# A macaron block's prologue: one queue for the large loads, the second group's norm on ScalarE, masks ahead of the evacuations

## What was changed

The three loads of `w_qkv` move from ScalarE's queue to SyncE's: two behind the second group's rows, one behind the constants. On ScalarE the turned weights' evacuations change places with relu and tanh, the norm of group 1's rows (`y[0]`) is done by ScalarE with VectorE's scale and bias, and the third part of the weights is scaled later. On TensorE the transposes of the weights stand earlier for two parts and later for the third, and z's transposes stand ahead of `folded_vo`. On VectorE the casts of the constants move behind two of the low halves of the folds, and the mix of group 1 ahead of the other two. In the first, short slot (s = -1) ScalarE writes the masks ahead of the evacuations of the heads.

```diff
@@ -136,6 +136,7 @@
         s_ident, s_const, s_ffn_weights, s_mu, s_gam, s_wgates, s_wout = (
             sem(n) for n in ("s_ident", "s_const", "s_ffn_weights", "s_mu", "s_gam", "s_wgates", "s_wout"))
         s_wqkv = [sem(n) for n in ("s_wq", "s_wk", "s_wv")]
+        s_norm1 = sem("s_norm1")
         s_load0, s_load1, s_loadrest = (sem(n) for n in ("s_load0", "s_load1", "s_loadrest"))
         s_pad, s_scaled, s_wg, s_tr, s_trc = (sem(n) for n in ("s_pad", "s_scaled", "s_wg", "s_tr", "s_trc"))
         s_fold, s_foldhi, s_foldlo, s_foldvo = (sem(n) for n in ("s_fold", "s_foldhi", "s_foldlo", "s_foldvo"))
@@ -183,13 +184,20 @@
 
         @block.sync
         def _(sp):
+            def weights_in(part):
+                c = slice(1024 * part, 1024 * part + 1024)
+                sp.dma_start(wqkv_st[:, c], w_qkv[:, c]).then_inc(s_wqkv[part], 16)
+
             sp.dma_start(x[:, 0:TILES, :], x_tiles[:, 0:TILES, :]).then_inc(s_load0, 16)
             sp.dma_start(cst[:, 0:128], consts[:, 0:128]).then_inc(s_ident, 16)
             sp.dma_start(ffn_st[:, 1, :], w_k).then_inc(s_ffn_weights, 16)
             sp.dma_start(ffn_st[:, 0, :], w_r).then_inc(s_ffn_weights, 16)
             sp.dma_start(ffn_st[:, 2, :], w_v).then_inc(s_ffn_weights, 16)
             sp.dma_start(x[:, TILES:2 * TILES, :], x_tiles[:, TILES:2 * TILES, :]).then_inc(s_load1, 16)
+            weights_in(0)
+            weights_in(1)
             sp.dma_start(cst[:, 128:], consts[:, 128:]).then_inc(s_const, 16)
+            weights_in(2)
             sp.dma_start(wout_st, w_out.rearrange("(j p) c -> p j c", p=128)).then_inc(s_wout, 16)
             sp.dma_start(x[:, 2 * TILES:, :], x_tiles[:, 2 * TILES:, :]).then_inc(s_loadrest, 16)
 
@@ -315,20 +323,20 @@
                 i.then_inc(s_tr, 1)
                 holder[7] = (s_trc, 1)
                 turn(6, y[0], s_yTp[0], 1, s_y[0], s_yT[0])
+                transposed_weights(0)
                 ffn_k(7, 0, 0)
                 ffn_r(6, 0, 0)
-                transposed_weights(0)
+                transposed_weights(1)
                 ffn_v(7, 0, 0)
-                transposed_weights(1)
-                transposed_weights(2)
                 pe.wait_ge(s_trc, 5)
                 folded_qk(0)
                 folded_qk(1)
                 turn(6, y[0], s_yTp[0], 2, s_y[0], s_yT[0])
+                transposed_weights(2)
+                turn(7, z, s_zTp, 1, s_z, s_zT)
                 pe.wait_ge(s_trc, 7)
                 pe.wait_ge(s_wout, 16)
                 folded_vo(0, (4, 5))
-                turn(7, z, s_zTp, 1, s_z, s_zT)
                 pe.wait_ge(s_zsplit, 1)
                 for h in range(HEADS):
                     if h % 8 == 0:
@@ -467,9 +475,6 @@
             act.dma_start(gam[:, :], gamma.rearrange("(p a) -> p a", a=1)).then_inc(s_gam, 16)
             act.dma_start(mu[:, 0:1], mu_r.rearrange("(p a) -> p a", a=1)).then_inc(s_mu, 16)
             act.dma_start(mu[:, 1:2], mu_k.rearrange("(p a) -> p a", a=1)).then_inc(s_mu, 16)
-            for part in range(3):
-                act.dma_start(wqkv_st[:, 1024 * part:1024 * part + 1024], w_qkv[:, 1024 * part:1024 * part + 1024]
-                              ).then_inc(s_wqkv[part], 16)
             act.dma_start(wg[:, :], w_gates).then_inc(s_wgates, 16)
             act.dma_start(gate_bias[:, :], b_gates.rearrange("(a h) -> a h", a=1).to_broadcast([128, HEADS])
                           ).then_inc(s_wgates, 16)
@@ -531,18 +536,25 @@
                 turned(6, 0, 0)
                 act.wait_ge(s_gam, 16)
                 scaled_weights(0)
-                relu(7, 0, 0)
                 scaled_weights(1)
-                tanh(6, 0, 0)
                 weights_out(0)
                 weights_out(1)
-                scaled_weights(2)
-                for b in range(2, 6):
-                    weights_out(b)
+                relu(7, 0, 0)
+                tanh(6, 0, 0)
+                weights_out(2)
+                weights_out(3)
+                act.wait_ge(s_norm1, 1)
+                for i in range(TILES):
+                    op = act.activation(y[0][:, i:i + 1, :], x[:, TILES + i:TILES + i + 1, :], ACT.Identity,
+                                        scale=nscale[:, TILES + i:TILES + i + 1], bias=nbias[:, TILES + i:TILES + i + 1])
+                op.then_inc(s_y[0], 1)
                 folded_out(0)
                 act.wait_ge(s_mix[0], 1)
                 turned(6, 0, 1)
+                scaled_weights(2)
                 folded_out(1)
+                weights_out(4)
+                weights_out(5)
                 turned_z(7, 0)
                 folded_vo_out(0, (4, 5))
                 for h in range(HEADS):
@@ -571,6 +583,14 @@
                                             bias=nbias[:, c:c + 1])
                     op.then_inc(done, 1)
 
+                def masks(q):
+                    act.wait_ge(s_exp, 2 * (QUADS * g + q) + 4)
+                    for i in range(2):
+                        op = act.activation(S[:, i, :].rearrange("p (h n) -> p h n", n=WINDOW),
+                                            keys_seen[:, 1 - q % 2, i, :].unsqueeze(1).to_broadcast(
+                                                [128, HEADS, WINDOW]), ACT.Copy)
+                    op.then_inc(s_mask, 1)
+
                 for q in quads:
                     quad = QUADS * g + q
                     if q == 2 and group(s + 2):
@@ -586,6 +606,8 @@
                         for i in range(2):
                             act.wait_ge(s_shift, 2 * quad + 3 + i)
                             act.activation(P[(q + 1) % 2][:, i, :], S[:, i, :], ACT.Exp).then_inc(s_exp, 1)
+                    if s < 0:
+                        masks(q)
                     ahead, heads = heads_of(s, q)
                     for j, h in enumerate(heads):
                         query_out(2 + j, g + ahead, h)
@@ -599,13 +621,8 @@
                         turned(WORK_BANK[3, "T2"], 1, g - 1)
                     if q == 3 and group(s + 3):
                         relu(WORK_BANK[3, "k1"], 0, g + 3)
-                    if scored(s, q) and scored(s, q + 1):
-                        act.wait_ge(s_exp, 2 * quad + 4)
-                        for i in range(2):
-                            op = act.activation(S[:, i, :].rearrange("p (h n) -> p h n", n=WINDOW),
-                                                keys_seen[:, 1 - q % 2, i, :].unsqueeze(1).to_broadcast(
-                                                    [128, HEADS, WINDOW]), ACT.Copy)
-                        op.then_inc(s_mask, 1)
+                    if s >= 0 and scored(s, q) and scored(s, q + 1):
+                        masks(q)
                     if group(s):
                         act.wait_ge(s_u, quad + 1)
                         for b in range(4):
@@ -720,6 +737,10 @@
                     op = yield from chain
                     yield from link(op)
 
+                def signal(chain, done):
+                    op = yield from chain
+                    op.then_inc(done, 1)
+
                 def add(gg):
                     dve.wait_ge(s_gv[0], gg + 1)
                     rows = x[:, TILES * gg:TILES * gg + TILES, :]
@@ -742,21 +763,17 @@
                 dve.wait_ge(s_load1, 16)
                 together(link(moments(1, 1, range(TILES))))
                 together(link(aggregates(1)))
-                second = linked(scale_and_bias(4, 8))
-                for _ in range(4):
-                    next(second)
+                second = scale_and_bias(4, 8)
                 dve.wait_ge(s_yT[0], 1)
                 dve.tensor_tensor(xk[0][:, :].rearrange("p (b n) -> p b n", b=2), yT[0][:, :, 1:],
                                   yT[0][:, :, 0:SEQ], ALU.subtract).then_inc(s_diff[0], 1)
                 dve.wait_ge(s_mu, 32)
                 mix(0, 0)
-                together(second)
+                for _ in range(7):
+                    next(second)
                 dve.wait_ge(s_relu[0], 1)
                 dve.tensor_tensor(kact[0][:, :], kact[0][:, :], kact[0][:, :], ALU.mult).then_inc(s_kact[0], 1)
-                dve.wait_ge(s_const, 16)
-                dve.tensor_copy(eye_bf[:, :], cst[:, C_EYE:C_EYE + 32])
-                dve.tensor_copy(mask_bf[:, :, :], cst[:, C_MASK:C_MASK + 256].rearrange("p (k n) -> p k n", k=2))
-                dve.tensor_copy(blocks_r[:, :], cst[:, C_BLOCK:C_BLOCK + 128])
+                together(signal(second, s_norm1))
                 gated(7, 0, 0)
                 add(0)
 
@@ -766,14 +783,16 @@
                 together(link(aggregates(2)))
                 together(linked(scale_and_bias(8, 12)))
                 normalised(2, z, 0, s_z)
-                dve.wait_ge(s_yTp[0], 1)
-                normalised(1, y[0], 1, s_y[0])
                 fold_low(0)
                 fold_low(1)
+                dve.wait_ge(s_const, 16)
+                dve.tensor_copy(eye_bf[:, :], cst[:, C_EYE:C_EYE + 32])
```

(4 more changed lines are left out.)

## The program it belongs to

```python
def reference(x, gamma, W_qkv, W_gates, b_gates, W_out, W_r, W_k, W_v, mu_r, mu_k):   # x: (32, 256, 128), float32
    x = x + 0.5 * ffn(layernorm(x), W_r, W_k, W_v, mu_r, mu_k)
    x = x + attention(layernorm(x), gamma, W_qkv, W_gates, b_gates, W_out)
    x = x + 0.5 * ffn(layernorm(x), W_r, W_k, W_v, mu_r, mu_k)
    return x

def ffn(x, ...):
    x_prev = concatenate([zeros, x[:, :-1, :]], axis=1)
    xr, xk = mu_r * x + (1 - mu_r) * x_prev, mu_k * x + (1 - mu_k) * x_prev
    return sigmoid(xr @ W_r.T) * (square(relu(xk @ W_k.T)) @ W_v.T)

def attention(x, ...):                      # 16 heads of 64, windows of 32 tokens
    xn = rms_norm(x) * gamma
    q, k, v = split(xn @ W_qkv)             # each query sees its own window and the one before, causally
    out = softmax(mask(q @ k.T / 8)) @ v
    return (out * sigmoid(xn @ W_gates + b_gates)) @ W_out
```

## The kernel as it stood

| | before |
|---|---|
| time, median of 3 | 891.49 us |
| profiled execution: time, span | 891.55 us, 889.7 us |
| busy: TensorE, VectorE, ScalarE, GpSimd | 828.1, 718.2, 608.6, 102.4 us |
| mean granted clock of TensorE | 0.982 |
| TensorE busy, 0 to 10, 10 to 20, 20 to 30, 30 to 40 us | 0.00, 4.46, 6.61, 7.62 us |
| TensorE busy, 40 to 50, 50 to 60, 60 to 70, 70 to 80 us | 10.00, 9.47, 6.67, 9.05 us |
| granted clock in the same eight stretches | 1.00, 1.00, 1.00, 0.83, 1.00, 1.00, 0.83, 0.83 |
| TensorE busy in 200 to 800 us | 593.81 us of 600 |
| moved by DMA, 0 to 10, 10 to 20, 20 to 30 us | 205, 301, 181 GB/s |
| the last load of x (3 MB): issued, time to landing | 6.78 us, 21.1 us |

### Profiler output for the unedited kernel

One profiled execution on the slowest core, in us unless ns is written; L12 is line 12 of the kernel. 1 busy time (PEld: TensorE's weight loads), 2 busy tenths in 40 slices (PEclk: granted clock), 3 DMA queues, 4 the chain that ended last, 5 costly groups with the idle time before them and its releaser, 6 DMA issues.

```text
span 889.7 us, 17185 instructions
## 1 busy us (share of the span) xinstructions
PE 828.1 (93%) x6557; PEld 593.6 (67%) x6557; DVE 718.2 (81%) x2090; ACT 608.6 (68%) x1164; POOL 102.4 (12%) x96
## 2 busy tenths in 40 slices
PE   3788999999999999999999999999999999998873
PEld 2555766677767766776677767776777767765552
DVE  4677888888879888888888888888987888878842
ACT  2565768777786868677786868768686876757431
POOL 0000010111111111011111111111111111010102
PEclk9998999999999999999999999999999999999986
DMA  9200000000000000000000000000000000000000
GB/s 257 75 24 1 1 25 1 25 13 24 9 28 2 13 25 13 25 13 25 1 13 25 13 25 13 24 14 24 2 13 25 13 24 14 24 14 1 13 1 24
DMA packets 19169, 20.28 MB, mean 23 GB/s; under 512 B 1936, under 2 KB 13200, under 8 KB 19088
## 3 DMA queue, kind: packets, MB, share of 16 engines
q1 hardware_dynamic: 17936, 17.59, 6.3%
q10 hardware_dynamic: 1152, 1.59, 0.6%
HBM read 6.86 MB, written 4.19 MB: 12 GB/s over the span
## 4 chain that ended last, share of the span: by engine, by line
PE 54%; DVE 31%; ACT 10%; issue 2%; DMA 1%; POOL 0%; SPq 0%; POOLq 0%; DVEq 0%
PE ps L446 13%; PE ps L397 10%; PE ps L420 5%; DVE P L887 4%; PE ps L242 4%; ACT P_hi L584 4%; DVE m_half L846 4%; ACT t L502 4%; PE ps L235 4%; PE ps L265 3%; PE ps L267 3%; PE ps L266 3%; DVE shift_rows L855 3%; DVE d_half L865 2%; PE ps L426 2%
## 5 line engine op out<-in xcount | busy, mean ns | idle before, releaser
L446 PEld LDWEIGHTS ps<-fold_vo,U 128*128 128x128 f32 x2048 | 241.2, 194 | 7.0 <-ACT U L612 3.8
L446 PE MATMUL ps<-fold_vo,U 128*128 128x128 f32 x2048 | 243.0, 278 | 2.4 <-ACT U L612 2.2
L584 ACT ACTIVATE P_hi<-P 128x1024 f16<-128x1024 f32 x64 | 67.7, 1058 | 171.8 <-DVE P L887 171.8
L502 ACT ACTIVATE t<-ps 128x512 f32<-128x512 f32 x256 | 145.0, 603 | 12.0 <-PE ps L267 3.4
L612 ACT ACTIVATE U<-ps 128x512 f32<-128x512 f32 x256 | 132.4, 617 | 15.3 <-PE ps L426 15.3
L846 DVE TRANSPOSE_TENSOR_REDUCE m_half<-ps 128x16 f32<-128x512 f32 x128 | 89.5, 710 | 55.4 <-PE ps L397 49.1
L397 PE MATMUL ps<-t,zT 128*32 128x512 f32 x1024 | 124.7, 605 | 2.8 <-ACT ps L605 2.8
L898 DVE TENSOR_TENSOR P_lo<-P,P_hi 128x1024 f16<-128x1024 f32 x64 | 78.0, 1219 | 39.6 <-ACT P_hi L584 39.6
L265 PE MATMUL ps<-zT_hi,fold_qk_lo 128*128 128x512 f32 x256 | 101.3, 396 | 1.9 <-DVE zT_lo L702 1.9
L267 PE MATMUL ps<-zT_hi,fold_qk_hi 128*128 128x512 f32 x256 | 100.9, 394 | 0.0
L266 PE MATMUL ps<-zT_lo,fold_qk_hi 128*128 128x512 f32 x256 | 100.4, 392 | 0.0
(11 more groups left out here) (98 smaller groups left out, 1203.5 us busy)
## 6 DMA issues: line engine op xcount, KB each, us to landing
z_own<-z_parts SPq DMA_DIRECT2D x16, 256.0 KB, 2.3
out_dram<-x SPq DMA_DIRECT2D x16, 256.0 KB, 2.3
z_prev<-z_parts SPq DMA_DIRECT2D x16, 192.0 KB, 2.5
t<-in_L_attn_W_qkv_dram ACTq DMA_DIRECT2D x3, 512.0 KB, 8.0
z_prev<-z_parts SPq DMA_DIRECT2D x16, 48.0 KB, 2.1
x<-in_L_attn_x_dram SPq DMA_DIRECT2D x2, 256.0 KB, 6.6
t<-in_L_attn_W_out_dram SPq DMA_DIRECT2D x1, 512.0 KB, 9.7
cst<-in_constants_dram SPq DMA_DIRECT2D x1, 280.0 KB, 10.1
```

The source lines that it names most:

```text
L446: op = mm(work(q, "out")[:, 0:128], U[:, h, :, :].rearrange("p b q -> p (b q)"), fold_vo[:, h, :], start=(h == 0), stop=(h == HEADS - 1))
L502: act.activation(t[gg % 2][:, h, :], ps[:, bank, :], ACT.Copy).then_inc(s_tev, 1)
L584: act.activation(P_hi[:, :, :], P[q % 2][:, :, :], ACT.Copy).then_inc(s_phi, 1)
```

## A guess before measuring

TensorE bounds the kernel past 80 us; ahead of that a chain of waits through loads, VectorE and short TensorE work does. Terms of 9.6 us there and 2.2 us for masks sum to 11.8 us: 879.5 us, range 875 to 885.5.

## Measured

Change in run time: -1.2%.

The changed kernel took 880.27 us (median of four executions, 879.58 to 882.86) against 891.86 us before: ratio 0.9876, 95% interval 0.9842 to 0.991. Measured again in six more executions beside the kernel before, it took 883.9 us against 891.42 us: ratio 0.9911, interval 0.9895 to 0.9928. Over all ten it is 883.2 us. The forecast, 879.5 us in a range of 875 to 885.5, holds both.

The account below looks back on a forecast made before the run.

Parts of the forecast that it names:

- The steady part passes a shift through: Past 80 us: TensorE is busy nearly throughout at a fixed pace, so an earlier start reaches the end whole.
- The loads: Second group's rows: on one queue they should be there before VectorE asks at 9.0 us, saving 4.0 us.
- the rival: Loads: one queue carries less than two, x's rest lands at 46 us, time about 892 us; no separate chance given.
- The masks: Ahead of the first steady scores: masks written at once after the exponentials save 2.2 us; TensorE ready by about 62.9.
- The new order: Before the steady part: reordered work of the engines, apart from loads and masks, gains 5.6 us.
- The first feed-forward: Start: without the constants' casts in its middle and with the weights' transposes ahead, about 1.5 us more gained.
- The second group's norm: Behind z on VectorE, 1.11 us there: moving it to ScalarE gains 1.0 us.
- Z's turned copy: VectorE's 3.23 us wait for z's transposed copy shrinks by about 2.5 us, less 0.7 for casts moved in.
- The second group's mix: Ahead of the second group's feed-forward: two low halves, 1.28 us, go behind the mix and stop delaying it.
- The clock: Any stretch: the gain could fall short as the granted clock dips to 0.83 in other stretches; no size given.

## Afterwards

### Why the prediction was right in its time, and wrong in one large term

**Main cause.** The change makes the kernel about 8 us faster at an equal clock of TensorE (8.0 +- 0.6 us, an estimate by a line through the times and granted clocks of 93 executions of eight kernels). It does so ahead of the steady part: in the traces the first of the 64 high halves of the exponentials (P_hi, one for each step) came 6.81 us earlier, the last one 6.84 us earlier. At an equal clock, moving the loads of the projection weights behind the rows of the second group (group 1) alone gave 3.6 us (888.86 us measured against 891.74), writing the masks ahead of the evacuations alone gave 1.8 us (889.57 us), and what remains for the new order of the engines' work is 2.4 to 3.4 us (the change without its masks' move took 885.41 us, the change with the old loads 887.05 us). Most of the rest of the 11.6 us measured at first goes with the clock: those four executions had a granted clock of 0.983 to 0.987, which by the line is worth 2.7 us against the mean of before (0.981), and ten executions of the same kernel have a median of 883.2 us.

**The steady part passes a shift through.** Right. All 64 steps lie 6.8 to 6.9 us earlier in the trace of the changed kernel.

**The loads: 4.0 us forecast, 3.6 us at an equal clock.** Right. VectorE's wait of 3.99 us for the second group's rows vanished (statistics at 8.93 us instead of 13.00), since 1.5 MB of weights no longer ran beside them: the 64 KB of a feed-forward weight landed 3.4 us behind its issue instead of 8.1. With the loads alone moved these statistics began at 8.94 us, and with everything but the loads moved at 12.96. The Trainium skill's page "DMA: Bandwidth & Descriptors" (Issuing engines are not separate DMA queues) says that loads from different engines end on the same 16 DMA engines and interleave. The trace agrees: one queue moved 309 GB/s from 10 to 20 us where two had moved 301. So the rival, that one queue carries less and the last load of x comes at 46 us, was wrong: it landed 20.0 us behind its issue at 6.76 us, before anything asked for it. A single trace can hide the term: in that of the loads alone TensorE ran the first heads at half rate, and the last P_hi came only 1.43 us earlier.

**The masks: 2.2 us forecast, 1.8 us at an equal clock.** Right. The masks start at 58.02 us, directly behind the exponentials, and the first steady scores lie 7.51 us behind those of the first, short slot instead of 9.75. With the masks' move alone it was 7.52 us, with everything but that move 9.74.

**The new order: 5.6 us forecast, 2.4 to 3.4 at an equal clock.** This is the step that failed. It counted what each engine would no longer wait for, one after the other, and not what TensorE would have to do in that time. Its four parts are read from traces; none was run by itself:

- The first feed-forward was to come 1.5 us earlier still, as the weights' transposes stand ahead of it. By the statistics behind it, it came 0.7 us later than the loads allowed (3.36 us earlier against 4.07). In the five traces with this order it lay between 0.7 us later and 0.65 us earlier than that, and with small matmuls that kept TensorE at full rate it was 0.7 us earlier: never 1.5. TensorE, with these rows, did the transposes in 1.97 us, twice the 1.04 us of before, and they held the feed-forward's first matmul 0.5 us behind its mix; the second part's transposes held the product with W_v until 18.24 us, when VectorE had its input ready at 17.00. The changed kernel's transposes and its first feed-forward matmuls, then transposes of the kernel before:

```profile
11.97 1.97 PE L283 MATMUL ps<-cst,t 128*128 128x128 f32 x8 [1.79 <-ACT t L512]
...
13.73 1.92 PE L243 MATMUL ps<-xk,ffn_wT 128*128 128x512 f32 x2
```

```profile
20.73 1.04 PE L275 MATMUL ps<-cst,t 128*128 128x128 f32 x8
```

- The second group's norm, handed from VectorE to ScalarE, gave its 1.0 us, but VectorE lost 0.8 us of it to GpSimd (last section).
- Z's turned copy gained more than forecast: its split into a high and a low part started 6.16 us earlier, 2.6 us beyond what the steps before it had gained (1.8 forecast, with the casts in between).
- The second group's mix, put ahead of two low halves of the folds (1.28 us, with a gain of as much forecast), gained nothing. It ended 7.35 us earlier, at 31.02 us, but the matmul that it feeds stands in TensorE's program behind the first three heads and started at 34.92 us; 1.28 us later the mix would still have been in time. These heads waited for ScalarE to evacuate the folds, then ran at 1.2 GHz, 0.43 us for a matmul instead of 0.23. The rows of the changed kernel (idle time and its releaser in brackets):

```profile
30.27 0.75 DVE L703 SCALAR_TENSOR_TENSOR xk<-xk,mu,yT 128x512 f32<-128x512 f32 x1
...
31.15 0.77 PE L273 MATMUL ps<-zT_hi,fold_qk_lo 128*128 128x512 f32 x1 [1.27 <-ACT fold_vo L528]
...
34.92 1.02 PE L243 MATMUL ps<-xk,ffn_wT 128*128 128x512 f32 x2
...
39.23 0.69 DVE L708 SCALAR_TENSOR_TENSOR tanh_r<-tanh_r,ps 128x512 f32<-128x512 f32 x1 [5.95 <-PE ps L250]
```

VectorE then idles 5.95 us for TensorE: a wait of VectorE was turned into work queued on TensorE. Taking half of the folds and their evacuations from ahead of the first head, in a further kernel, shortened that head's delay by 1.26 us, left 0.8 us at the short slot's scores and nothing measurable in the time (882.78 us against 883.2). How much the order of heads and feed-forward alone costs wasn't tried.

**The clock.** The forecast named it only as a way to fall short. That the first measurement, 880.27 us, lay so near to 879.5 us was luck: the clock made up for the failed term. 11.8 us were forecast (which from 891.49 us gives 879.7), 8 are the change's, and about 3 (2.7 by the line) came from executions with less time at 1.2 GHz. Two traces of the changed kernel agree to 0.01 us at the last P_hi and end 2.2 us apart, at a granted clock of 0.78 and 0.72 in the last stretch. There the same instructions are seen to take longer at the lower clock; for whole executions, what a microsecond at 1.2 GHz costs rests on the line alone. With small matmuls filling TensorE's idle time from 7 to 31 us the half-rate stretch under the folds and heads went away and the scores came 1.94 us earlier, but another came at 61 to 68 us and took 1.3 us back; the time, 881.75 us, isn't clearly better. What decides where in an execution the half-rate stretches fall stays open.

### What to carry to other kernels

Put large loads that are needed late behind the small ones that are needed first, on the same queue: a second queue moved no more data here, and it made the early loads late. No run kept the second queue and issued the weights later, so the order of the loads and the single queue aren't told apart. When a sum takes waits away from one engine, follow each to the engine that must then do the work, and read in its own program what stands ahead of it. Before a gain of some us in a kernel like this is put down to a change, compare executions at the same granted clock; here 10 us at the lower clock are worth 3.7 us by the line.

### What the runs showed of the hardware

- How much time TensorE spends at half rate differs between executions of the same program (granted clock 0.979 to 0.987 over ten executions of the changed kernel, which took 879.58 to 884.97 us). In the two traces of that kernel the prologues agree to 0.1 us and the tails don't. With the masks' move alone taken back, the code up to the short slot's scores is the same, and they came at 48.79 us instead of 51.75; whether that is chance or belongs to that kernel stays open.
- The granted clock's record can read 1.00 where the rows show half rate: in the changed kernel eight transposes at 11.97 us took 1.97 us at a recorded 1.00, and eight at 20.73 us in the kernel before took 1.04 us.
- An operation of VectorE was held by one of GpSimd. In the changed kernel GpSimd's difference of group 1 falls into VectorE's chain for z's scale:

```profile
22.71 1.04 POOL L947 TENSOR_TENSOR xk<-yT 128x512 f32<-128x512 f32 x1 [22.27 <-ACT yT L484]
22.78 0.99 DVE L691 TENSOR_TENSOR rt<-nscale 128x4 f32<-128x4 f32 x1
```

The same operation takes 0.16 us elsewhere in that chain, and it ends 0.02 us behind GpSimd's. It was so in the second trace of this kernel too (0.99 us), and with small matmuls filling TensorE's idle time. The Trainium skill's page "SBUF — State Buffer" (Who interferes with whom) says that a VectorE instruction with two inputs in SBUF and a GpSimd instruction that reads SBUF exclude one another, the later one waiting for the whole of the earlier. The rows agree with that; no run here moved GpSimd's operation away, so what it costs the kernel is only read from the trace (0.8 us at this point).
